# A language-model tower: order of routing steps between its two attentions

### What does this kernel compute?

```python
h = _L0_tok_ref(x, ...)                              # embedding rows and a low-rank term
h = h + _L0_attn_ref(_layernorm(h, axis=-1), ...)    # 16 heads, keys: the top 30% by importance
h = h + _L0_ffn_ref(_layernorm(h, axis=-1), ...)     # 8 experts, top 2, and a shared expert
h = h + _L1_attn_ref(_layernorm(h, axis=-1), ...)    # latent projections, causal
h = h + _L1_ffn_ref(_layernorm(h, axis=-1), ...)     # 32 experts, top 4
```

```python
scores = jax.nn.sigmoid((xf @ gate_w.T).astype(jnp.float32))
biased = scores + expert_bias
_, sel = jax.lax.top_k(biased, TOP_K)                 # TOP_K = 2 of 8 experts
...
order = jnp.argsort(flat_sel, stable=True)
...
routed_in = (xf[token_ids] * scores_sorted[:, None]).astype(x.dtype)
...
h = jnp.square(jax.nn.relu(h.astype(jnp.bfloat16)))   # up product of the token's expert
...
hs = jnp.square(jax.nn.relu(xf @ shared_w_up.T))      # the shared expert, for every token
shared_out = hs @ shared_w_down.T
```

### What was edited?

Batch 0's `xrank`, `xslot` and `xrow` stand behind batch 1's first output product (`xpr`, 1, 0, 0) instead of between and behind the later ones; its `xeid` stands just before batch 1's last two statistics. A new step `pw` does the weight copies of batch 0's first two pairs behind the first shared up products. Batch 1's four `xpick` steps stand ahead of the second shared expert's down products instead of behind the first pair's transpose.

```diff
@@ -164,13 +164,13 @@
     r0, r1 = route_steps(0), route_steps(1)
     shared, lat = [shared_steps(c) for c in range(NQ)], [latent_steps(c) for c in range(NQ)]
     up = len(HCH)
-    out = [("left",)] + p1[:at[0]] + r0[:4] + p1[at[0]:at[1]] + r0[4:5] + p1[at[1]:at[2]] + r0[5:]
-    out += [("xrow", 0)] + p1[at[2]:at[3]] + norms + shared[0][:up] + shared[1][:up] + shared[0][up:]
-    out += columns + shared[1][up:]
+    out = [("left",)] + p1[:at[0]] + r0[:4] + p1[at[0]:at[0] + 1] + r0[4:6] + [("xrow", 0)] + p1[at[0] + 1:at[2]] + r0[6:]
+    out += p1[at[2]:at[3]] + norms + shared[0][:up] + [("pw", q) for q in range(2)] + shared[1][:up] + shared[0][up:]
+    out += columns + r1[:4] + shared[1][up:]
     for qq in range(-2, B * NQ0):
         out += pair_steps(qq)
         if qq == -2:
-            out += r1[:5]
+            out += r1[4:5]
         elif qq == -1:
             out += r1[5:] + [("xrow", 1)]
         elif 0 <= qq - NQ0 - 3 < 8:
@@ -1138,7 +1138,9 @@
                         shared_add(*i, *at[:2])
                     elif what == "xrow":
                         rows_by_gate(*i)
-                    elif what == "pt":
+                    elif what == "pw":
+                        pair_weights0(0, *i)
+                    elif what == "pt" and i[0] * NQ0 + i[1] >= 2:
                         pair_weights0(*i)
                     elif what == "pu":
                         pair_square(*i)
```

### What did one profiled run look like?

One profiled execution on the slowest core, in us unless ns is written; L12 is line 12 of the kernel. 1 busy time (PEld: TensorE's weight loads), 2 busy tenths in 40 slices (PEclk: granted clock), 3 DMA queues, 4 the chain that ended last, 5 costly groups with the idle time before them and its releaser, 6 DMA issues. The chain is left out here.

```text
span 1056.0 us, 15928 instructions
## 1 busy us (share of the span) xinstructions
PE 853.3 (81%) x5260; PEld 500.2 (47%) x5260; DVE 652.2 (62%) x1645; ACT 506.1 (48%) x789; POOL 370.3 (35%) x437
## 2 busy tenths in 40 slices
PE   4757989999989776897389999999987579998800
PEld 2424433333546655554134444444453468988700
DVE  2486456777437477758498888888634644345523
ACT  1232235666654287524205666666655146665500
POOL 7682500000003364565402222222213765055165
PEclk9889858999978889997769999999998789999955
DMA  4113852342404134223904876666202989799653
GB/s 140 24 61 65 170 94 40 48 70 41 131 1 155 53 116 131 66 85 91 178 30 61 161 160 147 143 142 126 66 2 72 391 258 315 240 294 279 205 156 104
DMA packets 133104, 134.90 MB, mean 128 GB/s; under 512 B 13936, under 2 KB 116512, under 8 KB 131872
## 3 DMA queue, kind: packets, MB, share of 16 engines
q1 hardware_dynamic: 123920, 107.66, 40.3%
q0 software_dynamic: 9104, 26.23, 8.5%
HBM read 73.92 MB, written 65.82 MB: 132 GB/s over the span
## 5 line engine op out<-in xcount | busy, mean ns | idle before, releaser
L1313 ACT ACTIVATE arena<-ps 128x1024 f32<-128x1024 f32 (+5 forms) x288 | 241.0, 881 | 188.2 <-PE ps L1597 186.8
L1636 PE MATMUL ps<-ks,arena 96*128 96x307 bf16 (+4 forms) x640 | 189.2, 344 | 26.5 <-DVEq L1231 20.0
L1597 PE MATMUL ps<-arena,ks 97*128 97x512 bf16 (+5 forms) x576 | 156.2, 356 | 3.2 <-DMA arena<-mT 2.5
L909 DVE TENSOR_REDUCE mA<-ps 128x1 f32<-128x512 f32 (+3 forms) x216 | 134.9, 664 | 21.4 <-PE ps L1641 12.4
L1614 PE MATMUL ps<-arena 128*32 128x512 f32 (+5 forms) x1152 | 138.9, 555 | 1.9 <-ACT arena L1313 0.6
L1636 PEld LDWEIGHTS ps<-ks,arena 96*128 96x128 bf16 x640 | 58.2, 100 | 158.0 <-issue 67.9
L909 DVE TENSOR_REDUCE mbf<-ps 128x1 bf16<-128x307 f32 x256 | 104.1, 470 | 28.7 <-PE ps L1636 28.0
L1243 DVE COPY tail<-wbig 128x512 f32 x128 | 56.5, 441 | 80.3 <-issue 50.8
L850 POOL DMA_INDIRECT oN<-sorted_y,wk_sb x64 | 61.5, 961 | 95.3 <-DMA sorted_y<-tail 65.6
L736 POOL TENSOR_TENSOR post<-eps 128x1 f32<-128x1 f32 x64 | 12.3, 193 | 214.7 <-ACT arena L1313 214.7
L1597 PEld LDWEIGHTS ps<-arena,ks 97*128 97x128 bf16 (+2 forms) x576 | 59.4, 113 | 35.8 <-ACT arena L1313 8.9
(11 more groups left out here) (225 smaller groups left out, 1427.2 us busy)
## 6 DMA issues: line engine op xcount, KB each, us to landing
ks<-sorted_x SPq DMA_DIRECT2D x64, 256.0 KB, 4.0
sorted_y<-tail SPq DMA_DIRECT2D x64, 256.0 KB, 3.2
sorted_x<-wk_sb SPq DMA_DIRECT2D x10, 1280.0 KB, 8.7
arena<-q_parts SPq DMA_DIRECT2D x96, 128.0 KB, 5.1
wbig<-in_e_w SPq DMA_DIRECT2D x8, 1024.0 KB, 16.3
q_parts<-arena SPq DMA_DIRECT2D x16, 384.0 KB, 2.5
ks<-k_parts SPq DMA_DIRECT2D x48, 128.0 KB, 7.7
sorted_x<-wk_sb SPq DMA_DIRECT2D x2, 1792.0 KB, 11.7
```

The lines of the kernel that those rows point to most:

```text
L909: nc.vector.tensor_reduce(o, ps[:, bank, 0:per * w].rearrange("p (j k) -> p j k", j=per), AX.X, ALU.max).then_inc(free[bank], 1)
L1313: nc.scalar.activation(pT[0:n, g % 2, 2 * pair:2 * pair + 2, 0:w], ps[0:n, 2 * pair:2 * pair + 2, 0:w], ACT.Exp).then_inc(p_in[layer], 1)
L1597: mm = pe.matmul(ps[0:n, 2 * pair + j, 0:w], ks[0:QROWS + 1, a, hd, c * chunk:c * chunk + n], qs[0:QROWS + 1, a, hd, qh * QW + q0:qh * QW ...
L1636: mm = pe.matmul(ps[:, bank, j * w:(j + 1) * w], qs[0:QROWS, a, hd + j, qt * P:(qt + 1) * P], ks[0:QROWS, a, hd + j, k0:k0 + w], start=(j ...
```

### How long did it take before?

| what | value |
|---|---|
| median of 3 runs | 1055.83 us (1051.48 to 1066.31) |
| profiled execution | 1057.8 us, span 1056.0 us |
| TensorE (PE) busy | 853.3 us, 81% of the span |
| VectorE (DVE) busy | 652.2 us, 62% |
| ScalarE (ACT) busy | 506.1 us, 48% |
| GpSimd (POOL) busy | 370.3 us, 35% |
| mean granted TensorE clock | 0.885 of full speed |

### Did it help?

New time over old: 0.9883, so faster.

The changed kernel takes 1046.54 us in the median of 15 runs (1040.56 to 1056.32), beside 1056.79 us for the kernel before (15 runs, 1051.48 to 1066.73). The ratio is 0.9883, with a 95% interval of 0.9853 to 0.9914: it is faster by 12.4 us, with an interval of 9.1 to 15.5 us (1056.79 times one minus the ratio and its bounds), and the two medians lie 10.3 us apart. Medians and ranges in this text are of all runs, while a ratio leaves out runs more than 1.5% above the fastest of their kernel, so the two can differ. The profiled execution has a span of 1044.7 us and a mean granted clock of 0.900.

The account below looks back on a forecast made before the run. Between the attentions a chain across engines was the limit: batch 0's slots, row scatters, row loads, expert pairs. Waits of 0.89 + 5.19 = 6.1 us, plus about 1 us of clock, gave 1049 us, range 1041 to 1056.

Parts of the forecast that it names:

- Two waits go, 0.89 and 5.19 us, in sum 6.1 us: Between the attentions, TensorE stops waiting for the first loaded rows (0.89 us) and batch 1's choice (5.19 us).
- The choice fits into an idle stretch of VectorE: Batch 1's choice, some 4 us long, fits VectorE's 8.67 us of idle time before 355.68 us.
- Batch 1's scatter moves by the same 6 to 7 us: Batch 1's scatter, starting at 371.34 us and awaited by TensorE at 397.82 us, moves forward 6 to 7 us.
- About 1 us comes back from the clock: A shorter pause may restore some of the clock, 0.66 from 360 to 380 us, for about 1 us more.
- The shift reaches the end nearly whole: Everything up to the second attention hangs behind the expert pairs, so the 6 to 7 us shift lasts nearly whole.
- The way to lose: VectorE's scaling and copies, ahead of batch 1's residual adds, delay normalization and TensorE; a new 5.19 us stop makes 1061 us.

Follow-up runs that it names:

- the second timing: The changed kernel unaltered, timed again beside the kernel before: 1046.68 us (12 runs; ratio 0.9943, interval 0.9906 to 0.9979, to 1055.04 us).

### Why was the prediction right, and where its size was off?

The main cause of the gain in the changed stages is that TensorE no longer waits for batch 1's choice of experts. That wait was 5.19 us in the trace before and 5.13 us in a second trace of the same kernel, and it is absent in both traces of the changed kernel. With the choice alone moved forward it is absent too, and the time from the first pair's transpose to batch 1's first scatter, with the wait for the pair's rows added, falls by 4.8 us (12.72 to 7.94); with the choice alone put back, the wait returns with 4.20 us. This is read from traces: the timings of these two kernels, with ratios of 0.9982 (0.9947 to 1.0017) and 0.9983 (0.9938 to 1.0027) to the kernel before, show no gain clear of noise.

The prediction said 1049 us, from 1041 to 1056; the kernel took 1046.54 us, and 1046.68 us in the second timing. Its steps in turn:

- *Two waits go, 0.89 and 5.19 us, in sum 6.1 us.* This held. From the start of batch 0's choice to the first pair's up product it is 48.26 us before and 42.19 us after, 6.07 us less, and 5.23 us less between a second pair of traces, one more of each kernel (47.46 and 42.23). The parts do not add up one by one, though: with only batch 0's scatter moved forward the 0.89 us went, but the wait behind it grew to 6.25 us and the kernel took 1055.93 us, with a ratio of 1.0017 to the kernel before, timed along with it at 1053.29 us. Batch 0's scatter itself came 4.7 us sooner, not some 5.5. And TensorE did not work without a long pause until its last shared product: it had also waited 1.28 us for VectorE's squares ahead of the first shared down products, which the sum left out and which the move of the slots took away.
- *The choice fits into an idle stretch of VectorE.* It did: it ran from 344.62 to 348.95 us, in what had been an idle stretch of 8.67 us, and the residual additions behind it waited for TensorE for another 0.77 us.
- *Batch 1's scatter moves by the same 6 to 7 us.* It moved by 7.6 us (53.77 to 46.18 us behind batch 0's choice) and by 6.7 us in the second pair of traces. The size beyond the two waits came from the copies, which the prediction took as a mere move. With the choice still early and only the copies put back the stretch from the first pair's transpose to this scatter was 8.10 us, with them early 5.11 us: the second pair's copies no longer stand ahead of the scatter either.
- *About 1 us comes back from the clock.* This is the step that failed. The first up product did speed up, from 1.49 to 0.83 us. But the clock was lost elsewhere: the last 24 shared products took 8.38 us in the changed kernel and 7.12 us before, and the 32 gate products ahead of them 4.12 and 3.71 us. That took back what the lost 1.28 us wait had given: the first transpose came 41.07 us behind batch 0's choice, as far as before without its wait (41.94 less 0.89). In the second pair of traces the shared products took 8.43 and 7.12 us. Nothing came back later either: from batch 1's first scatter to the second attention it took 158.62 instead of 158.88 us, and 160.89 instead of 158.14 us in the second pair.
- *The shift reaches the end nearly whole.* The start of the second attention came 7.85 us sooner behind batch 0's choice, as much as the scatter had gained. In the second pair of traces it was 4.0 us (211.10 to 207.11) after 6.7 us at the scatter, so part of it can be lost on the way. The means of the two pairs are 211.88 and 205.96 us, a gain of 5.9 us.
- *The way to lose*, copies that wait on VectorE for weights still loading, did not come: they ran at 332.79 us with no idle time ahead.

So the sum of 7 us is near what the traces show for the changed stages, 5.9 us, and near the second timing, 6.0 us with an interval of 2.2 to 9.9 (1055.04 us times one minus the ratio and its bounds). The first timing's 12.4 us is more than these stages hold. Of the 11.3 us between the two first spans, 6.29 us lie ahead of the first changed step, and no term of the sum stood for them. That the forecast came within 2.5 us of the measured time is in part luck: the size of the clock's term was wrong, and a gain ahead of the change was not foreseen. The start of batch 0's choice lay anywhere from 308.94 to 317.57 us in eight traces whose code up to there is the same. It was late, 315.45 to 317.57 us, in four of them: both of the kernel before and those with only the choice or only the slots moved. It was early, 308.94 to 311.28 us, in the other four: both of the changed kernel and those with only the choice or only the copies put back. So it may go with the program. But the kernel with the choice put back, early in its trace with a span of 1044.5 us, ran anywhere from 1044.14 to 1063.11 us (median 1056.16), so one trace does not tell where a kernel's runs lie. Whether the change has any part in that stage stays open.

The Trainium skill, page "Perfetto Trace Analysis", section "Optimization Strategy", advises to look for the gaps between slices on the engine in question and to find what instruction ends them. The trace agrees here: the 5.19 us gap on TensorE named the VectorE instruction (L1003) whose move took the gap away.

### What carries over to other kernels?

When two waits stand one behind the other on the engine that matters, look for the one that ends last: the early scatter alone gave nothing (ratio 1.0017), because the choice behind it still ended the next wait, 47.71 us behind the start of batch 0's choice against 47.53 us before. A small chain that another engine can do while it waits anyway, here 4.3 us of choice in an idle stretch of 8.67 us, belongs ahead of the work that it would else follow, and so do copies whose data are there early. Where the gain is a few microseconds, compare stages from a common start within the trace, since code that was not changed moved by up to 8.6 us between traces.

### What did the hardware show that was not expected?

The granted clock fell while TensorE was recorded as busy without a gap. These are the stretches of the changed kernel by 2 us, with PE's busy time and instructions, its granted clock, the DMA share and GB/s:

```profile
340.00:342.00 2.00, 2.00 (x20) 1.00 0.19 66
342.00:344.00 2.00, 2.00 (x17) 0.82 0.10 33
344.00:346.00 2.00, 2.00 (x7) 0.50 0.19 66
```

TensorE was then at 32 gate products of 8 columns each, seen in its timeline with the shared products that follow:

```profile
340.16 4.12 PE L1698 MATMUL ps<-gw_sb,xT 128*128 128x8 f32 x32
...
344.14 8.38 PE L1739 MATMUL ps<-arena,ks 128*128 128x256 f32 x24
```

The shared products began at the lower of the two levels, 1.2 GHz, and took 8.38 us. In the kernel with the copies put back, the same gate products (337.88 us, 3.71 us long) were followed by shared products at 2.4 GHz throughout, which took 5.44 us. The Trainium skill, page "TensorE: Matmul & The Clock Gate", section "What's actually happening", says that a hardware block sets the clock by how busy the engine has lately been, and lists two states, 1.2 and 2.4 GHz. The trace agrees on the two levels, 0.50 and 1.00 (0.82 is the mean of a stretch in which it fell), but a full busy time in the profile's rows, 2.00 of 2.00 us, did not keep the clock up here.

The other case lies in code that was not changed. These are TensorE's stretches in the first attention, of the kernel before:

```profile
120.00:150.00 30.00, 25.41 (x76) 0.57 0.81 151
150.00:180.00 30.00, 29.89 (x136) 0.69 0.24 35
```

and of the changed kernel:

```profile
120.00:150.00 30.00, 24.83 (x80) 0.66 0.80 154
150.00:180.00 30.00, 29.50 (x187) 1.00 0.25 38
```

From 150 to 180 us the same code ran with a granted clock of 0.69 in one trace and 1.00 in the other, with 136 products against 187. In all four traces with a late choice of batch 0 the clock there was 0.69 to 0.71, in all four with an early one 0.99 to 1.00. This stage holds more than the 6.29 us ahead of the change: its first score product even started later in the changed kernel, at 124.75 us against 121.31. What made the clock differ is not shown.
